# Two-slot exponentials in the last turn, stacked router weights, a new order of the first loads and three moved steps in a cross-attention and expert kernel

### What is the reference?

```python
x = x + xattn(layernorm(x), ctx)     # x: 4 x 256 x 512, ctx: 4 x 1601 x 512, all float32
x = x + ffn(layernorm(x))

def xattn(query, key):               # 32 query heads of 16, 8 key/value heads, each for 4 query heads
    q, k, v = query @ Wq, key @ Wk, key @ Wv
    probs = softmax(q @ k.T * 16 ** -0.5)
    return (probs @ v) @ Wo

def ffn(hid):                        # 16 experts of 56 inner columns, the best 2 of each row
    probs = softmax(hid @ gate_w.T)
    vals, idx = top_k(probs, 2)      # vals divided by their sum, spread to w (rows x 16)
    h = silu(hid @ g.T) * (hid @ u.T)
    return einsum('bei,hei,be->bh', h, d, w)
```

### What was edited?

- Opening loads: token tiles 0 and 2 go out on SP ahead of Wv and Wk, tiles 1 and 3 on ACT. SP then waits until the second token block is in, loads raw tiles 0 and 1, Wq in two halves, and raw tiles 2 and on. POOL splits four pieces, the Wq halves apart.
- Opening compute: `first_values` orders the first product hi x hi, hi x lo, lo x hi, and each third waits for its own operands; the next block is turned two tiles at a time between the thirds of the first key product; turned tiles use four PSUM banks for the first eight.
- ACT copies the first turned tile ahead of issuing the second block's load; its first activation is a Sqrt; the Exp that loads the other table stands before the last copy of the second query job; DVE does that job's last row step ahead of its last remainder.
- The last row step of a job hangs at hook 5 instead of 6. The first scores hang at hook 6 instead of 5, and their two exponentials stand on either side of the last value copy.
- Loop entry: SP loads Wo behind the first group of work, and POOL splits it in the second group.
- Last turn: from slot 31 on, scores of both halves go to two neighbouring PSUM banks (three such pairs in turn), ACT takes one exponential of 1024 columns, and from slot 33 PE handles two slots at a time.
- Router: hi and lo of `gateT` stand side by side in the 128 columns, so 8 matmuls replace 12, and DVE adds the two halves of the turned logits. A third of the first gate product (4 matmuls) is moved ahead of the last `turn` of mix.

```diff
+    W_COLS = ((D + P, D + 2 * P), (D, D + P), (0, D // 2), (D // 2, D))
...
-                                                        for hook in (0, 2, 4, 6)]
-    SCORE_PLACE = (N_JOBS - 1, 5)
+                                                        for hook in (0, 2, 4, 5)]
+    SCORE_PLACE = (N_JOBS - 1, 6)
...
-        return turn_banks[t if t < 4 else t % 2]
+        return turn_banks[t % (4 if t < 8 else 2)]
...
-        load_weights(0, k.wv, D + P, D + 2 * P)
-        sp.wait_ge(first_loaded[2], 16)
-        load_weights(1, k.wk, D, D + P)
-        sp.wait_ge(first_loaded[3], 16)
-        load_weights(2, k.wq, 0, D)
-        for n in range(RING):
+        load_first(nc.sync, 0)
+        load_first(nc.sync, 2)
+        load_weights(0, k.wv, D + P)
+        load_weights(1, k.wk, D)
+        sp.wait_ge(tok_loaded[1], 16)
+        load_raw(0)
+        load_raw(1)
+        load_weights(2, k.wq)
+        load_weights(3, k.wq)
+        for n in range(2, RING):
             load_raw(n)
...
-                pe.wait_ge(turn_lo, t - 1)
+                pe.wait_ge(turn_lo, t - 1 if t >= 8 else t - 3)
...
+        def first_values():
+            for part, (p, q) in enumerate(((0, 0), (1, 0), (0, 1))):
+                if part == 0:
+                    pe.wait_ge(w_hi_done, 1)
+                    pe.wait_ge(turn_hi, 4)
+                elif part == 1:
+                    pe.wait_ge(w_ready, 1)
+                else:
+                    pe.wait_ge(turn_lo, 4)
...
             product(pe, kq_bank[i % 2][:, 0:cols(n)], lambda p, c: w[p][:, c, D:D + P],
-                    lambda p, c: tokT[n % 2][p][:, c, 0:cols(n)], range(C), between=between).then_inc(kq_ready, 1)
+                    lambda p, c: tokT[n % 2][p][:, c, 0:cols(n)], range(C),
+                    between=between if n > 0 else two_between).then_inc(kq_ready, 1)
...
+                if n == QUERIES[1] and m == C - 1:
+                    nc.scalar.activation(std[:, 0:1], k.eps[:], ACT.Exp)
                 take(first_product(n) + m, n)
...
-        for j in range(4):
-            nc.scalar.dma_start(tok[0][:, j, :], k.ctx[0, P * j:P * (j + 1), :]).then_inc(first_loaded[j], 16)
+        load_first(nc.scalar, 1)
+        load_first(nc.scalar, 3)
         act.wait_ge(eps_ready, 1)
-        nc.scalar.activation(std[:, 0:1], k.eps[:], ACT.Copy)
+        nc.scalar.activation(std[:, 0:1], k.eps[:], ACT.Sqrt)
+        turn(0, 0)
         act.wait_ge(first_loaded[1], 16)
         load(1)
-        for j in range(4):
+        for j in range(1, 4):
             turn(0, j)
         for n in range(N_JOBS):
             (queries_of if n in QUERIES else keys_of)(n)
-            if n == QUERIES[1]:
-                nc.scalar.activation(std[:, 0:1], k.eps[:], ACT.Exp)
...
+                if m == C - 1 and (n, m) in ROW_HOOKS:
+                    k.early_step_dve(dve, ROW_HOOKS[n, m])
                 kq_part(first_product(n) + m, n)
...
+        def wide_scores(h, i, t):
+            s = TILES * i + t
+            if t == 0:
+                pe.wait_ge(max_loaded[i], 32 * (h + 1))
+            if s < WIDE_FROM + 2:
+                pe.wait_ge(rows_free, k.row_pieces[1] - 1 + s - WIDE_FROM)
+            else:
+                pe.wait_ge(probs_ready, HALVES * h + 2 * (s - 2 if s >= WIDE_FROM + 3 else WIDE_FROM))
+            for half in range(2):
+                mm = pe.matmul(wide_bank(i, t)[0:keys(t), half, :],
+                               ks[i][ROWS * half:ROWS * half + SROWS, P * t:P * t + keys(t)],
+                               qs[i][ROWS * half:ROWS * half + SROWS, :], start=True, stop=True)
+            mm.then_inc(scores_ready, 2)
...
+                act.wait_ge(scores_ready, HALVES * (TURNS - 1) + 2 * s + 2)
+                nc.scalar.activation(probs[s % FOUR][0:keys(t), :].rearrange("p (a n) -> p a n", a=2),
+                                     wide_bank(i, t)[0:keys(t), :, :], ACT.Exp, scale=HD ** -0.5
+                                     ).then_inc(probs_ready, 2)
...
-        sp.wait_ge(k.w_turned, k.w_tiles)
-        sp.dma_start(k.wo_raw[:], k.wo.rearrange("(c p) n -> p c n", p=P)).then_inc(wo_loaded, 16)
...
         for i in range(FOUR):
             group(0, i, True)
+            if i == 0:
+                sp.wait_ge(k.w_turned, k.w_tiles)
+                sp.dma_start(k.wo_raw[:], k.wo.rearrange("(c p) n -> p c n", p=P)).then_inc(wo_loaded, 16)
...
-            product(pe, lt_bank[b % 2], lambda p, c: k.gateT[p][:, c, :],
-                    lambda p, c: k.xnT[p][:, c, S * b:S * (b + 1)], range(C)).then_inc(lt_ready, 1)
+            for p in range(2):
+                for c in range(C):
+                    mm = pe.matmul(lt_bank[b % 2], k.gateT[:, c, :], k.xnT[p][:, c, S * b:S * (b + 1)],
+                                   start=p == 0 and c == 0, stop=p == 1 and c == C - 1)
+            mm.then_inc(lt_ready, 1)
...
+            if t == NT - 1:
+                pe.wait_ge(k.w_lo, 3)
+                pe.wait_ge(added, NT - 1)
+                k.gate_piece(pe, 0)
             turn(t)
...
+        mark(V.tensor_tensor(logits[:], raw_logits[:, :, 0:E], raw_logits[:, :, E:], ALU.add))
```

149 lines of the change are left out of this document (96 added, 53 removed).

### What did one profiled run look like?

How to read it: one execution, slowest core, us unless ns; L and a number is a source line. 1 busy time by engine, 2 the same in 40 slices (tenths; PEclk the granted TensorE clock), 3 DMA queues, 4 the chain that set the end, 5 groups by cost and what they waited for, 6 DMA issues and landing times.

```text
span 842.0 us, 19942 instructions
## 1 busy us (share of the span) xinstructions
PE 822.0 (98%) x6698; PEld 468.2 (56%) x6698; DVE 649.4 (77%) x860; ACT 560.6 (67%) x1053; POOL 111.0 (13%) x270
## 2 busy tenths in 40 slices
PE   7999999999999999999999999999999999999998
PEld 6888666544444444444444444444444358888886
DVE  3446567589999999999999999999999968532424
ACT  4655333488888888888888888888888963211111
POOL 3800100230000200200200200200110502000000
PEclk9999999999999999999999999999999999999999
DMA  8997555151242233223223322422320040000101
GB/s 306 316 279 227 178 158 163 69 137 49 59 90 63 47 85 79 47 67 83 59 60 79 71 60 62 88 60 47 93 57 23 21 127 14 1 0 1 51 1 50
DMA packets 55748, 74.22 MB, mean 88 GB/s; under 512 B 14093, under 2 KB 37133, under 8 KB 55713
## 3 DMA queue, kind: packets, MB, share of 16 engines
q1 hardware_dynamic: 47904, 58.53, 27.4%
q10 hardware_dynamic: 7809, 15.21, 5.4%
HBM read 56.02 MB, written 17.70 MB: 88 GB/s over the span
## 4 chain that ended last, share of the span: by engine, by line
PE 90%; DVE 2%; ACT 2%; issue 2%; DMA 2%; POOL 1%; SPq 1%; POOLq 0%; ACTq 0%; DVEq 0%
PE psum L102 28%; PE psum L1024 27%; PE psum L985 16%; PE psum L1005 14%; PE psum L374 2%; PE psum L387 1%; DVE tokTlo L586 1%; POOL vg L799 1%; DVE piece_max L1113 1%; ACT tokThi L492 1%; DMA max_rows_dram<-max_rows 1%; ACT probs L1057 1%; DMA tok<-in_ctx_dram 1%; PE psum L1245 0%; PE psum L1476 0%
## 5 line engine op out<-in xcount | busy, mean ns | idle before, releaser
L1113 DVE TENSOR_REDUCE piece_max<-psum 128x2 f32<-128x804 f32 x512 | 488.8, 989 | 34.0 <-PE psum L985 32.2
L1057 ACT ACTIVATE probs<-psum 128x512 f32<-128x512 f32 (+1 forms) x832 | 451.3, 596 | 67.0 <-PE psum L1005 39.7
L1024 PE MATMUL psum<-probs,vg 128*32 128x256 f32 (+1 forms) x3328 | 265.6, 391 | 5.4 <-POOL vg L799 3.4
L985 PE MATMUL psum<-ks,qs 48*128 48x402 f32 x1024 | 208.5, 399 | 2.1 <-DVE piece_max L1113 1.9
L1005 PE MATMUL psum<-qs,ks 50*128 50x512 f32 (+1 forms) x832 | 189.4, 438 | 1.9 <-DMA qs<-max_rows_dram 1.1
L985 PEld LDWEIGHTS psum<-ks,qs 48*128 48x128 f32 x1024 | 96.4, 183 | 112.2 <-issue 67.3
L1024 PEld LDWEIGHTS psum<-probs,vg 128*32 128x32 f32 (+1 forms) x3328 | 66.5, 107 | 122.9 <-ACT probs L1057 99.0
L1005 PEld LDWEIGHTS psum<-qs,ks 50*128 50x128 f32 (+1 forms) x832 | 89.6, 180 | 75.9 <-ACT probs L1057 69.6
L586 DVE TENSOR_TENSOR tokTlo<-psum,tokThi 128x512 fp32r<-128x512 f32 (+1 forms) x60 | 39.7, 671 | 48.2 <-ACT tokThi L492 47.7
L492 ACT ACTIVATE tokThi<-psum 128x512 fp32r<-128x512 f32 (+1 forms) x60 | 34.5, 586 | 44.3 <-PE psum L374 44.2
L799 POOL COPY vg<-v 128x192 f32 (+1 forms) x64 | 15.3, 270 | 305.6 <-PE psum L1024 305.3
(11 more groups left out here) (145 smaller groups left out, 706.5 us busy)
## 6 DMA issues: line engine op xcount, KB each, us to landing
ks<-k_parts SPq DMA_DIRECT2D x64, 200.1 KB, 3.8
tok<-in_ctx_dram ACTq DMA_DIRECT2D x11, 1024.0 KB, 7.4
ks<-k_parts SPq DMA_DIRECT2D x64, 100.1 KB, 3.6
qs<-q_parts SPq DMA_DIRECT2D x64, 64.0 KB, 3.2
raw_pv<-pv SPq DMA_DIRECT2D x32, 128.0 KB, 2.6
k_parts<-outhi SPq DMA_DIRECT2D x12, 256.0 KB, 3.0
k_parts<-outlo SPq DMA_DIRECT2D x12, 256.0 KB, 3.4
x_tok<-in_x_dram ACTq DMA_DIRECT2D x8, 256.0 KB, 8.8
```

The source lines that it names most:

```text
L985: mm = pe.matmul(bank[:, half, 0:PIECE], qs[i % FOUR][rows, P * j:P * (j + 1)], ks[i % FOUR][rows, STARTS[piece]:STARTS[piece] + PIECE], s ...
L1024: mm = pe.matmul(pv_bank[32 * j:32 * (j + 1), :], vg[i % 2][0:keys(t), t, :], probs[s % FOUR][0:keys(t), S * j:S * (j + 1)], start=t == 0, ...
L1057: nc.scalar.activation(probs[s % FOUR][0:keys(t), HALF * half:HALF * (half + 1)], score_bank[n % HALVES % 3][0:keys(t), :], ACT.Exp, scale ...
L1113: nc.vector.tensor_reduce(both[:, :, step:step + 1], bank[:, :, 0:PIECE], AX.X, ALU.max).then_inc(rows_free, 1)
```

### What were the times without the change?

| | |
|---|---|
| median of three runs | 845.76 us |
| lowest, highest | 843.59, 849.41 us |
| the profiled execution | 843.86 us, span of its instructions 842.0 us |
| PE busy | 822.0 us (98% of the span), 6698 matmuls |
| DVE busy | 649.4 us (77%) |
| ACT busy | 560.6 us (67%) |
| POOL busy | 111.0 us (13%) |
| one exponential of 512 columns on ACT | 0.596 us, mean of 832 |
| DVE's last split of expert weights ends, its first addition of mix starts | 683.45 us, 688.63 us |
| chain that ended last | PE 90%, DVE, ACT, DMA and bare issue 2% each |

### What did the forecast say?

PE bounds the kernel, busy 449.5 of 454 us in the untouched middle, so gains lie where PE waits. Terms 1.3 + 1.3 + 2.6 + 0 + 1.1 + 2.2 + 1.8 = 10.3 off 843.86 give 833.6; predicted median 834, range 830 to 840.5.

### Did it help?

New time over old: 0.9873, so faster.

The changed kernel takes 836.87 us (median of 8 runs, 834.54 to 840.02), the kernel before 847.59 in runs on the same chip; the ratio is 0.9873, 95% interval 0.9835 to 0.9911. The prediction was 834.0, range 830 to 840.5. The profiled execution took 835.39 us, span 833.9 against 842.0. Several of these kernels, before and after among them, have executions some 10 to 25 us longer, and the ratios leave those out; those of them that were profiled stood at a granted clock of 0.50, the lower level of 1.2 GHz, for up to 51 us behind the entry of the loop, and are read here by distances outside that stretch.

A forecast was written before the change was run, and what follows sets the result against it.

The forecast's parts named there:

- opening: First product needs only hi copies and a PSUM bank wait goes, 2.0 us, less a new 0.7 wait: 1.3 us.
- Sqrt table, and the raw tiles behind it: Project: the 1.28 us Sqrt load moves to the start, ending PE's 1.35 us wait at 41.23; term 1.3.
- Exp table, DVE's order, clock: Second query job: maxima first shortens PE's wait by 0.9 us, and avoiding half clock saves 1.7; term 2.6.
- end of project: Earlier last maxima shorten a 0.51 us wait, but PE then waits on ACT; term 0, bounds -0.5 and +0.5.
- loop entry: Second group's maxima no longer queue behind Wo's 1 MB, so PE's 1.12 us wait goes; term 1.1.
- wide slots: Last turn: a slot takes 0.97 to 1.0 us instead of 1.094 over 21 slots; term 2.2, upper bound 2.7.
- mix: Four groups of logit matmuls go, 1.9 us; gate third counted at nothing, some 0.3 wait appears; term 1.8.
- the rival I gave 0.13: Tiles late in project: PE waits 2 us for raw tiles and loses the opening's 1.3; 837.3 us, chance 0.13.
- The hole in the transfers is filled better: Argument against late tiles: the transfer hole of 112 and 82 GB/s from 6 to 7.5 us gets used.
- The rival's slack of 3.5 us: Fifth raw tile in project: slack between Wq's split and PE's turn shrinks from 6.8 to 3.5 us; rival's chance 0.13.
- the prediction's own signs of being wrong: A raw tile waited for over 2 us, half clock staying, or wide slots over 1.05 us apart.
- The slower rival: Wide slots: PE and ACT take turns, 3.4 us a pair against 2.19, ten pairs lose 12 us; 847.8, chance 0.05.

The follow-up runs named there:

- the kernel with the old order: Changed kernel with DVE's old order at the end of the second query job, last remainder before the row maxima; wait 1.35 us, no run time given.
- the kernel where I had put both at 18: Changed kernel with both halves of Wq issued ahead of the first two raw tiles; 858.15 us in its first run, ratio to before 0.9963 over more rounds.

### Why the prediction came out, step by step

| step | forecast, us | in the profile | experiment |
|---|---|---|---|
| opening | 1.3 | 0.94 | parts not separated |
| Sqrt table, and the raw tiles behind it | 1.3 | -1.76 | raw tiles cost 3.26 (2.8 to 3.9) |
| Exp table, DVE's order, clock | 2.6 | 2.43 | order 0.84, table 0 |
| end of project | 0 | 0.38 | |
| loop entry | 1.1 | 1.31 | 1.11 |
| wide slots | 2.2 | 3.12 | 3.12 |
| mix | 1.8 | 1.97 | gate third 0.70 of it |
| rest | 0 | -0.3 | |
| sum | 10.3 | 8.1 | |

The third column is the difference of the gains at two neighbouring places of the section on the result.

**Opening.** Right in kind: the wait at 14.17 is gone, the new one is there (0.54 for 0.7), and in the median profile the first product stands at 8.45 for the 8.25 forecast. The two queues, which I costed at nothing, may carry up to 0.8 of it (9.28 against 8.45), by order and not by rate; one profile that lies 0.19 behind the slowest of the twelve doesn't settle it. The Trainium skill's rule (DMA: Bandwidth & Descriptors, "Issuing engines are not separate DMA queues") holds in these numbers, 1.5 MB by 7.4 and 7.8 us; what I drew from it, that the part gains nothing, is in doubt, since the order of landing changed.

**Project** is where the forecast failed, in the rival I gave 0.13. The Sqrt wait went as forecast. "The hole in the transfers is filled better", the argument against the rival, did not come true. The hole moved, and from 6 to 9 us the flow was 172, 74 and 322 GB/s, where before it was 123, 190 and 408:

```profile
7.00:8.00 1.00, 0.98 (x9) 0.75 (x7) 0.84 (x2) 0.88 (x2) 0.92 (x2) 1.00 0.25 74
```

And with 1 MB of query tokens ahead of it and then the tails beside it, Wq's second half landed at 26.09 instead of 17.05 for the whole. The rival's slack of 3.5 us was used up, and the waits stood at the third and the fifth raw tile. It had 2 us and the opening's 1.3 in it; the tiles cost 3.26. What the step left out is which transfers stand ahead of Wq in both queues once SP waits. Of the prediction's own signs of being wrong the first profile of after shows none (the longest raw-tile wait is 1.84 us for the 2 it names, and no half clock), but the second profile of the same kernel shows two, 2.37 us and the half clock behind it. That the first shows none was luck.

**Exp and DVE's order.** The number, 2.43 for 2.6, was hit by luck for its larger half. The order's 0.9 is shown (0.84). The 1.7 of clock is in the two profiles, but the same 1.35 us wait in the kernel with the old order left the clock at 1.00: this wait may bring the half clock and need not. At like clock the forecast would have been 8.6, and 6.0 to 6.4 came.

**Loop entry** held, mechanism and size (1.11 by the experiment, 1.31 between the two profiles, for 1.1), as did the **end of project**, within its bounds.

**Wide slots** beat the upper bound of 2.7. The size of the step was wrong at both engines. ACT's 1024-column exponentials are 1.07 us long and overlap by 0.15, not 0.05:

```profile
L1161 ACT ACTIVATE probs<-psum 128x1024 f32<-128x1024 f32 x19 | 17.9, 1068 | 0.3 <-PE psum L1107 0.3
```

And PE, which I held at 0.44 + 0.57, does a pair's four score matmuls in 0.78 (672.65 to 673.43) and its sixteen probs x v in 1.05: 0.92 a slot. So 0.92 it is, for the 0.97 to 1.0 forecast; over 21 slots that is the missing microsecond. The slower rival, turns of 3.4 us a pair, was nowhere near: a pair takes 1.83.

**Mix.** 1.8 for 1.97, but the working was off in two places that cancel. The chain of DVE and ACT does bind (0.47 at 709.49), so the logits ahead of it win less than their 0.47 each (1.27 for the 1.9, by difference; the stacked logits were not undone alone); the gate third, counted at nothing, wins 0.70, because work that is moved from behind a chain into a wait inside it no longer lengthens what follows. Of the 0.3 us of wait foreseen at the turn of the shares, 0.2 came.

One step that gave a microsecond more than forecast (wide slots) thus stands against one that cost three (raw tiles); the median came out 2.9 us above the forecast, in the range. Going by time multiplied by clock, some 4 of the 10.7 us between the medians are granted clock, for which the forecast had 1.7: the median came nearer to the forecast than the mechanisms did. The ratio, 0.9873, is past the 1% to which the forecast gave 0.68; its interval reaches back to 0.9911.

### What carries over to other kernels?

Before an issue order is changed, list for each transfer the MB that stand ahead of it in all queues and divide by the flow that the trace shows. Here that named the late tile, but not always its time: Wq's halves came at 17.7 and 19.2 us where I had put them at 17 and 20, and at 20.7 and 22.8 in the kernel where I had put both at 18. Where the flow is full, a load moved up is paid by the one moved down. Work taken from behind a chain into a wait of that chain is won, though the wait seems to be filled for nothing. Price a wider instruction not by the overlap of the narrow one (0.05 us here, 0.15 for the wide), and PE's share anew in the new grouping.

### What did the runs show of the hardware that I had not expected?

**The clock behind a wait.** In these fourteen profiles every wait of PE of 1.96 us or more behind the start (1.96, 2.29, 2.37, 3.19, 4.17, 4.96) ended in 3.4 us or more at a granted clock of 0.50 (behind the longest, 4.96, the fall began 1.8 us before the wait ended); in the first 45 us, waits of 1.84 and less did not. But the 1.35 us at the second query job brought it in before and not in the kernel with the old order, the 0.5 us at the entry of the loop brought none in nine profiles and 3.4 to 51 us in five, and 0.94 us at the second group's scores brought 14 us in the one profile that had it, where before's 1.12 at the same place brought none. What tells these apart is open.

**The first transposes.** The same sixteen transposes of the opening's tokens took 1.91 to 3.09 us in different executions, at a granted clock that reads 1.00 in all of them. That alone moves the first product by over a microsecond, and no difference of that size between two openings can be read from one profile each.

**A load of few partitions.** While the tails' 520 KB (65 partitions) were in flight together with Wq's second half, the flow fell:

```profile
20.00:22.00 2.00, 2.00 (x15) 1.68 (x14) 0.69 (x1) 0.64 (x2) 1.28 (x2) 1.00 1.10 280
22.00:24.00 2.00, 2.00 (x13) 1.68 (x12) 0.69 (x1) 1.52 (x3) 2.00 (x1) 1.00 1.03 258
24.00:26.00 2.00, 1.82 (x10) 1.16 (x9) 0.44 (x1) 0.76 (x2) 0.17 (x1) 1.00 0.56 158
```

From 374 GB/s at 16 to 20 us to 280, 258 and 158. With the tails issued 2.1 us later the fall came later too, 374 at 20 to 22 and 194 at 22 to 24, and Wq's second half landed 4.6 us sooner: they hold it up. That the 65 partitions are the reason was not tried.
